# Masks off the TensorE products in two attentions, one statistics pass folded away, and the last bias moved to GpSimd

**Profile.** How to read it: one execution, slowest core, us unless ns; L and a number is a source line. 1 busy time by engine, 2 the same in 40 slices (tenths; PEclk the granted TensorE clock), 3 DMA queues, 4 the chain that set the end, 5 groups by cost and what they waited for, 6 DMA issues and landing times. The chain is left out here.

```text
span 3193.1 us, 58074 instructions
## 1 busy us (share of the span) xinstructions
PE 2496.9 (78%) x17785; PEld 1551.8 (49%) x17785; DVE 1968.6 (62%) x4503; ACT 991.2 (31%) x1746; POOL 1039.5 (33%) x1478
## 2 busy tenths in 40 slices
PE   4585999999999926696889499996376588898557
PEld 2253444444444414474666366664244466666335
DVE  5894666666666644355666566666687466666441
ACT  2222444444444402242222122221132133333222
POOL 3447888888888610001111000000245200000010
PEclk9796999999999958898999799998687799999878
DMA  2240111111111160000000100000122233333410
GB/s 64 79 90 26 46 42 42 44 43 42 42 42 42 35 186 4 14 0 22 1 0 0 43 1 0 0 0 1 31 66 76 75 114 114 114 115 113 133 40 26
DMA packets 101830, 157.10 MB, mean 49 GB/s; under 512 B 13528, under 2 KB 41232, under 8 KB 101232
## 3 DMA queue, kind: packets, MB, share of 16 engines
q1 hardware_dynamic: 95128, 145.30, 14.7%
q10 hardware_dynamic: 6624, 10.82, 1.2%
HBM read 99.59 MB, written 56.49 MB: 49 GB/s over the span
## 5 line engine op out<-in xcount | busy, mean ns | idle before, releaser
L708 POOL TENSOR_SCALAR one_hot<-places,slot 128x256 bf16<-128x256 f32 x512 | 460.8, 920 | 13.4 <-POOL slot L705 13.4
L784 DVE TENSOR_REDUCE maxima<-banks 128x1 f32<-128x384 f32 (+1 forms) x512 | 256.5, 522 | 214.2 <-PE banks L892 206.9
L1428 DVE SCALAR_TENSOR_TENSOR sums<-banks,gates_chunk,sums 128x128 f32<-128x128 f32 x800 | 224.2, 343 | 76.0 <-PE banks L1501 75.9
L1489 PE MATMUL banks<-xn_turned,w 128*128 (+1 forms) x400 | 209.7, 607 | 63.0 <-DVE w L1402 42.5
L2730 ACT ACTIVATE p_windowed<-banks 128x512 f32<-128x512 f32 (+1 forms) x256 | 146.4, 572 | 340.9 <-PE banks L2802 340.9
L1501 PEld LDWEIGHTS banks<-w,hidden 128*128 128x128 f32 x1600 | 207.5, 192 | 91.2 <-issue 80.1
L1393 POOL TENSOR_TENSOR x<-x,sums 128x512 f32 x16 | 20.3, 1269 | 625.9 <-DVE sums L1428 625.9
L1501 PE MATMUL banks<-w,hidden 128*128 128x128 f32 x1600 | 213.8, 277 | 5.7 <-DVE hidden L1411 4.4
L2683 DVE TENSOR_REDUCE maxima<-banks 128x2 f32<-128x512 f32 x192 | 132.1, 688 | 110.7 <-PE banks L2775 110.6
L1411 DVE SCALAR_TENSOR_TENSOR hidden<-banks,b,gelu 128x512 f32<-128x512 f32 x136 | 102.0, 751 | 131.1 <-ACT gelu L1467 131.1
L888 PE MATMUL banks<-k_stack,q_stack 72*128 72x384 bf16 (+1 forms) x512 | 157.7, 320 | 26.1 <-DVE q_stack L800 26.1
(11 more groups left out here) (421 smaller groups left out, 5739.2 us busy)
## 6 DMA issues: line engine op xcount, KB each, us to landing
head_sums<-sums SPq DMA_DIRECT2D x128, 256.0 KB, 2.0
q_stack<-q_parts SPq DMA_DIRECT2D x128, 144.0 KB
k_stack<-k_parts SPq DMA_DIRECT2D x128, 144.0 KB
value_sums<-head_sums SPq DMA_DIRECT2D x40, 256.0 KB
inverses<-inverse_denominators ACTq DMA_DIRECT2D x40, 256.0 KB
q_linear<-q_parts SPq DMA_DIRECT2D x64, 144.0 KB
k_linear<-k_parts SPq DMA_DIRECT2D x64, 144.0 KB
gates_by_unit<-turned_gates SPq DMA_DIRECT2D x32, 256.0 KB, 5.3
```

The lines of the kernel that those rows point to most:

```text
L708: ins = pool.tensor_scalar(hot[u][:, t], places[:], slot8[:, t:t + 1], None, ALU.is_equal)
L784: v.reduce_max(mx[:, 0, t:t + 1], ps[:, lo:hi], AX).then_inc(reduced.sem, 1)
L1428: ins = v.scalar_tensor_tensor(out=acc[:, u, t], in0=pr.ps[:, 4 + n % 2, t * D:(t + 1) * D], scalar=gc[:, u, t, e:e + 1], in1=acc[:, u, t] ...
L1489: mm = pe.matmul(h_ps(n), w1[:, i, 0:P], x, start=True, stop=True)
```

**Old kernel.**

| | before |
|---|---|
| time, median of 3 (lowest to highest) | 3190.68 us (3184.49 to 3193.01) |
| profiled execution, its time / its span | 3194.78 us / 3193.1 us |
| busy in the span: PE, DVE, ACT, POOL | 78%, 62%, 31%, 33% |
| mean granted TensorE clock | 0.904 of full speed |
| layer-0 attention, a 50 us slice (600 to 650): PE, DVE, POOL busy | 46.33, 33.29, 40.36 us |
| layer-3 projection, 2350 to 2400: PE, DVE, POOL busy | 35.96, 42.97, 24.60 us |
| layer-3 attention, 2600 to 2650: PE, DVE, POOL busy | 45.25, 32.53, 3.04 us |
| layer-3 attention, GpSimd memsets ahead of its first loads | 16 of 0.95 us each |

**Task.**

```python
# layer 0: 16 heads of 8 features; three softmaxes: a band, 256 chosen keys, the first 64 keys
band = jnp.abs(idx[:, None] - idx[None, :]) <= 128
attn = jnp.where(band[None, None], attn, -jnp.inf)
local_out = softmax(attn) @ v
out = (local_out + topk_out + global_out) / 3.0
...
# layer 3 (its input is already ln(x)); ffn = clip(x @ sign(w).T * scale + bias)
xn = _ln(x, g1, b1)
attn_out = _swa(xn, ...)      # softmax over the window of 128 keys up to the query
ssm_out = _linattn(xn, ...)   # causal linear attention
mixed = (attn_out + ssm_out) @ Wo + bo
x1 = x + mixed
h = _ln(x1, gm, bm)
return x1 + gelu(h @ W1 + b1m) @ W2 + b2m
```

**Patch.** In the layer-0 attention the mask product on the scores by query goes; VectorE adds the mask while it takes the maximum (one tensor_tensor_reduce instead of one reduce). In the layer-3 attention the mask product on the scores by key goes, and GpSimd zeroes the probabilities outside the window with affine_select; the value products of head n-1 move from behind key group 2 to behind key group 4. In both, less is zeroed before the first head, partly by VectorE, and loads are issued ahead of stores. The inner statistics stage goes: the normalised x has mean zero and variance var·rstd², so its second rstd is worked out in the statistics stage before, and the projection normalises x itself, with GpSimd keeping the copy. The mixing stage no longer adds the mixed result to x; in the MLP stage GpSimd adds x1 and the output bias to x, and the one-row bias products go. The L1 and L2 layers are untouched.

```diff
+                if twice:
+
+                    v.tensor_tensor(ssq[:], var[:], pr.rstd[:], ALU.mult).then_inc(dv, 1)
+                    v.wait_ge(dv, 2)
+                    v.tensor_tensor(ssq[:], ssq[:], pr.rstd[:], ALU.mult).then_inc(var_done, 1)
+                    v.wait_ge(std_done, 2)
...
-                for t in (*qst, *kst, *ksel, *kglob, *mrow, *v_loc, *v_top, *v_glob):
-                    pool.memset(t[:], 0.0).then_inc(zeroed, 1)
...
+                for u in range(SETS):
+                    for t in (qst[u], kst[u]):
+                        v.memset(t[2 * QR:MROW].bitcast(F32), 0.0).then_inc(rows_zeroed, 1)
...
-                        ps = take(n, G_LOC[t])
+                        hold(v, pr.gate_v, scored.sem, scored.at(n * NG + G_LOC[t]))
                         lo, hi = (P if t == 0 else 0), (2 * P if t == TPB - 1 else 3 * P)
-                        v.reduce_max(mx[:, 0, t:t + 1], ps[:, lo:hi], AX).then_inc(reduced.sem, 1)
+                        v.tensor_tensor_reduce(out=seen[:, t, lo:hi], in0=query_ps(G_LOC[t])[:, lo:hi],
+                                               in1=mask[:, lo:hi], scale=1.0, scalar=LOW, op0=ALU.add, op1=ALU.max,
+                                               accum_out=mx[:, 0, t:t + 1]).then_inc(reduced.sem, 1)
...
-                        pe.matmul(ps[:, lo:hi], qst[u][0:KQ, t * P:(t + 1) * P],
-                                  kst[u][0:KQ, (t - 1) * P + lo:(t - 1) * P + hi], start=True, stop=False)
-                        sides = slice(2 if lo else 0, 1 if hi == 2 * P else 3, 2)
-                        ends = lambda x: x[:, 0:3 * P].rearrange("p (b c) -> p b c", b=3)[:, sides]
-                        mm = pe.matmul(ends(ps), pr.idb[:], ends(mask[:]), start=False, stop=True)
+                        mm = pe.matmul(ps[:, lo:hi], qst[u][0:KQ, t * P:(t + 1) * P],
+                                       kst[u][0:KQ, (t - 1) * P + lo:(t - 1) * P + hi], start=True, stop=True)
...
-def l3_inner_statistics(pr):
...
+                def keep(k, u, j):
+                    hold(pool, pr.gate_p, xn_ready.sem, xn_ready.at(k))
+                    pool.tensor_copy(pr.x1[:, ds(k * CH, CH), :], xnc[:, u]).then_inc(x1_kept.sem, 1)
...
-                    v.sem_inc(pr.gate_v, 1)
-                    v.tensor_copy(xnc[:, u], pr.x1[:, ds(k * CH, CH), :]).then_inc(xn_ready.sem, 1)
-                    v.tensor_tensor(x2c[:, u], pr.x1[:, ds(k * CH, CH), :], bc(pr.mean2[:, ds(k * CH, CH)], D),
-                                    ALU.subtract).then_inc(x2_sub.sem, 1)
-                    v.wait_ge(x2_sub.sem, x2_sub.at(k))
-                    v.tensor_tensor(x2c[:, u], x2c[:, u], bc(pr.rstd2[:, ds(k * CH, CH)], D),
+                    v.wait_ge(x1_kept.sem, x1_kept.at(k - 2))
+                    v.tensor_tensor(xnc[:, u], pr.X[:, ds(k * CH, CH), :], bc(pr.mean[:, ds(k * CH, CH)], D),
+                                    ALU.subtract).then_inc(x1_sub.sem, 1)
+                    v.wait_ge(x1_sub.sem, x1_sub.at(k))
+                    v.tensor_tensor(xnc[:, u], xnc[:, u], bc(pr.rstd[:, ds(k * CH, CH)], D),
+                                    ALU.mult).then_inc(xn_ready.sem, 1)
+                    v.wait_ge(xn_ready.sem, xn_ready.at(k))
...
+                for t in (*v_win, *v_lin, *mrow):
+                    pool.memset(t[:], 0.0).then_inc(values_zeroed, 1)
...
+                def cut_windows(n, u):
+
+
+                    for half in range(2):
+                        hold(pool, pr.gate_p, exped.sem, exped.at(n * NW + 2 * half + 1))
+                        p = p_win[u][:, CH * half:CH * (half + 1)]
+                        pool.affine_select(p[:, :, 0:P], p[:, :, 0:P], [[0, CH], [1, P]], ALU.is_ge, 0.0,
+                                                   base=0, channel_multiplier=-1)
+                        later = CH - half
+                        pool.affine_select(p[:, 0:later, P:2 * P], p[:, 0:later, P:2 * P], [[0, later], [-1, P]],
+                                           ALU.is_gt, 0.0, base=0, channel_multiplier=1).then_inc(cut.sem, 1)
+
...
+                    exp(n, u, 2)
                     take(n - 1, 1 - u % 2, j)
-                    exp(n, u, 2)
...
-                            s = ps[:, i * 2 * P:i * 2 * P + w]
-                            pe.matmul(s, kst[u][0:KM, t * P:(t + 1) * P], qst[u][0:KM, t * P:t * P + w],
-                                      start=True, stop=False)
-                            mm = pe.matmul(s, pr.idb[:], mask_k[:, 0:w], start=False, stop=True)
+                            mm = pe.matmul(ps[:, i * 2 * P:i * 2 * P + w], kst[u][0:KM, t * P:(t + 1) * P],
+                                           qst[u][0:KM, t * P:t * P + w], start=True, stop=True)
...
-                    pe.wait_ge(exped.sem, exped.at(n * NW + NW - 1))
+                    pe.wait_ge(cut.sem, cut.at(n * 2 + 1))
...
-                        if g == NT2 and not (isinstance(n, int) and n == 0):
+                        if g == NW and not (isinstance(n, int) and n == 0):
                             values(n - 1, 1 - u % 2)
...
-                    x = pr.X[:, k * CH:(k + 1) * CH, :]
-                    v.tensor_tensor(x, x, m32[:, k % 2], ALU.add)
...
+                def part(k, u, j):
+                    x = pr.X[:, ds(k * CH, CH), :]
+                    pool.tensor_tensor(x, x, pr.x1[:, ds(k * CH, CH), :], ALU.add).then_inc(x1_added.sem, 1)
+                    hold(pool, pr.gate_p, x1_added.sem, x1_added.at(k))
+                    pool.tensor_tensor(x, x, b2[:].unsqueeze(1).broadcast_to([P, CH, D]), ALU.add)\
+                        .then_inc(biased.sem, 1)
...
+                    hold(v, pr.gate_v, biased.sem, biased.at(k))
...
-                            pe.matmul(s, hid[:, u, i, t * P:(t + 1) * P], w2[:, i], start=i == 0, stop=False)
-                        mm = pe.matmul(s, ones[:], b2[:], start=False, stop=True)
+                            mm = pe.matmul(s, hid[:, u, i, t * P:(t + 1) * P], w2[:, i], start=i == 0, stop=i == U - 1)
...
-                l3_inner_statistics(pr)
```

More of the change, by code:

```diff
@@ L171, in _, with statistics @@
                 sp.wait_ge(loaded, 48)
-def statistics(pr, norm=False, of=None):
+def statistics(pr, norm=False, of=None, twice=False):
     nc = pr.nc
@@ L236, in _ @@
                     v.reciprocal(pr.inorm[:], nrm[:])
+                if twice:
[3 more added lines that the diff above has]
+                    v.wait_ge(std_done, 2)
+                    v.reciprocal(pr.rstd2[:], nrm[:])
             @block.scalar
@@ L244, in _ @@
                     nc.scalar.activation(nrm[:], ssq[:], ACT.Sqrt).then_inc(std_done, 1)
+                if twice:
+                    act.wait_ge(var_done, 3)
+                    nc.scalar.activation(nrm[:], ssq[:], ACT.Sqrt, bias=eps[:]).then_inc(std_done, 1)
 def split_rows(pr, ctx, name):
@@ L613, in l0_attention @@
         mask = pr.sb(ctx, "band_mask", [P, 3 * P], BF16)
+        seen = pr.sb(ctx, "masked_scores", [P, TPB, 3 * P], BF16)
         mx = pr.sb(ctx, "maxima", [P, V3, TPB])
@@ L619, in l0_attention @@
         sums = [pr.sb(ctx, f"sums{u}", [P, CW]) for u in range(2)]
-        zeroed = pr.sem(ctx, "zeroed")
+        rows_zeroed = pr.sem(ctx, "rows_zeroed")
+        values_zeroed = pr.sem(ctx, "values_zeroed")
         consts = pr.sem(ctx, "consts")
@@ L639, in l0_attention @@
         CONSTS = 2 + SETS + 2 * 2
-        ZEROED = 2 * SETS + 2 * 3 + 4 + 2 * 2 + 2 * 2
+        ROWS = 2 * SETS + 2 * 2 + 4 * 2
+        VALUES = 3 * 2 + 2 * 2
         value_ps = pr.ps[:, 7]
@@ L676, in _ @@
                 for u in range(SETS):
+                    sp.wait_ge(rows_zeroed, 2 * (u + 1))
                     load(u, u)
@@ L679, in _ @@
                     for u in range(SETS):
+                        load(j * SETS + u + SETS, u)
                         store(j * SETS + u, u % 2)
-                        load(j * SETS + u + SETS, u)
                 for u in range(SETS):
@@ L688, in _ @@
             def _(pool):
-                for t in (*qst, *kst, *ksel, *kglob, *mrow, *v_loc, *v_top, *v_glob):
-                    pool.memset(t[:], 0.0).then_inc(zeroed, 1)
+                for t in (*v_loc, *v_glob, *mrow):
+                    pool.memset(t[:], 0.0).then_inc(values_zeroed, 1)
                 for u in range(2):
[L692 to L696, removed]
+                    pool.memset(p_loc[u][:, 0, 0:P], 0.0).then_inc(values_zeroed, 1)
+                    pool.memset(p_loc[u][:, TPB - 1, 2 * P:3 * P], 0.0).then_inc(values_zeroed, 1)
+                pool.wait_ge(values_zeroed, VALUES)
                 pool.wait_ge(consts, 16 * CONSTS)
+                pool.wait_ge(rows_zeroed, ROWS)
                 def one_hots(n, u, part):
@@ L761, in _ @@
                 v.sem_inc(reduced.sem, 4)
-                v.wait_ge(zeroed, ZEROED + 4)
+                for u in range(SETS):
+                    for t in (qst[u], kst[u]):
```

(98 more changed lines are left out.)

6 lines of the change are left out of this document (1 added, 5 removed).

**After the run.** Faster: a run takes 4.3% less time than it did.

The changed kernel takes 3051.39 us (median; 3048.35 to 3058.33) against 3189.05 us for the kernel before, measured beside it: a ratio of 0.957 (95% interval 0.956 to 0.959), 138 us less. The forecast was 3028 us, with 2985 to 3078 us as its range; the measured time lies within it. The profiled execution has a span of 3056.6 us, at a mean granted clock of 0.909.

The account below looks back on a forecast made before the run. TensorE's order of work was taken to bound both attentions. Gains of 70 + 16 + 25 + 10 + 32 - 5 + 12 + 3 = 163 us off 3191 gave 3028 us, range 2985 to 3078 us.

Parts of the forecast that it names:

- Moving the value products ahead of the transposes: Layer-3 attention: value products move ahead of the transposes of the maxima, which waited 51.4 us for VectorE; up to 0.8 us a head.
- The eight mask products: Layer-3 attention: eight mask products go, 0.8 us a head; VectorE then paces at 6.3 to 6.4 us; with the move 70 us.
- The shorter starts: Layer-3 start loses 16 GpSimd memsets of 0.95 us ahead of the first loads, 16 us; layer-0 start 10 us.
- Layer 0, 0.4 us a head: Layer-0 attention: 0.75 us of masks a head go, but VectorE's two-operand maxima get a little longer; 0.4 us a head, 25 us.
- The separate statistics stage: Inner statistics: eight chunks of 3.94 us, with the barrier 32 us, all on the path; the projection takes 5 us more.
- The mixing stage: Mixing stage: 3 us gained.
- The MLP, 12 us: MLP: loses 32 pairs of bias products at 0.4 to 0.48 us, 12 us.
- The way to a slower kernel: Layer 0: fused mask and maximum well over 1 us, VectorE over 14 us a head, kernel 3210 us; slower given 0.025.

**Why the prediction was right, and where its terms were wrong.**

The kernel became 138 us faster, 3051 us where 3028 us was forecast. The main cause is the layer-3 attention, 61 us: 44 us because each of its 64 heads takes 0.70 us less, and 19 us because the first head starts sooner, with some 1 us lost again at the end. Six versions of its heads show what the 0.70 us are made of; the kernel before and the change are two of them:

| us a head | value products behind key group 2 | behind key group 4 |
|---|---|---|
| mask as TensorE products | 7.47 (before) | 6.99 |
| GpSimd cuts the probabilities | 7.96 | 6.77 (the change) |
| mask left out | 6.85 | 6.77 |

The two parts of the change overlap. Moving the value products alone gives 0.48 us, leaving the mask out alone gives 0.62 us, and both together give 0.70 us; what comes second brings only 0.22 or 0.08 us. But a kernel that needs the mask and gives it to GpSimd without the move loses 0.49 us.

- **Moving the value products ahead of the transposes hides the wait for the maxima, up to 0.8 us a head.** Right in kind: alone the move takes 0.48 us off a head. The wait, 51.4 us in all, fell to 2.7 us, and with the masks kept TensorE was 98% busy. The move is also what makes the cut on GpSimd pay: with the cut and the old place the head takes 7.96 us and the kernel 3128 us. TensorE reaches the value products before GpSimd is done and stands there 0.43 us a head, and its wait for the maxima is 0.44 us longer, since VectorE's two small steps on the maxima take 0.83 us beside the cut instead of 0.39. With the cut left out as well, that order takes 6.85 us, so the cut itself cost 1.11 us there; in the new place it costs nothing (6.766 us without it, 6.767 us with it).
- **The eight mask products are 0.8 us of TensorE a head, and VectorE then paces at 6.3 to 6.4 us.** The first half was about right (TensorE's busy time fell by 0.84 us a head against the same order with masks, by 0.67 us against the kernel before), the second failed. The forecast counted 1.1 us a head for mask and move together, 70 us; measured are 0.70 us, 44 us. The failed step is VectorE's pace, which was VectorE's work of about 5 us and one round trip of the transposes, so some 1.4 us. The work was right, 4.9 us. But the transposes now stand behind the value products, and VectorE's wait for them, 0.75 us a head before, became 1.60 us; with 0.2 us of other gaps that makes 6.77 us. TensorE in turn waits for VectorE twice a head, 0.41 and 0.36 us. TensorE is 89% and VectorE 73% busy there, and leaving GpSimd's cut out changes nothing. That this ring of waits is what sets 6.77 us is read from the timeline and not shown. Taking the value products out of it did not give the 6.4 us that it would promise: without any mask and with the value products in the old place the head took 6.85 us, and VectorE waited 1.13 us a head for query scores that stand behind those products.
- **The shorter starts, 16 us in layer 3 and 10 us in layer 0.** Right: the first copies of the maxima come 18.7 and 9.6 us earlier.
- **Layer 0, 0.4 us a head out of 0.75 us of mask products.** Measured 0.28 us, some 16 to 18 us where 25 were forecast. The forecast laid the loss to a dearer VectorE operation, and that step failed. The fused one takes 523 ns against 522; the accumulator read of 83 ns behind it runs beside the next operation, and with plain maxima over bare scores VectorE was busy only 0.07 us a head less and the head only 0.05 us shorter. Instead, TensorE's busy time fell by less than the 0.75 us, by 0.6 us a head (from 12.24 to 11.65 us), and its idle time rose by 0.3 us a head, from 0.9 to 1.2. The two waits that grew make up that rise: for ScalarE's exponentials before the local scores by key, from 0.02 to 0.20 us a head, and for VectorE's maxima before the scores of the chosen keys, from 0.04 to 0.16 us. Which of them holds the head was not tried.
- **The separate statistics stage, 32 us, with 5 us back in the projection.** Right: 32.8 and 7.4 us. **The mixing stage, 3 us:** 2 us.
- **The MLP, 12 us.** Measured 24 us, so this term was mis-sized by half. The price of a bias pair was taken from its own busy time and the next start behind it, 0.41 to 0.48 us; its real price is what it adds to the spacing of the groups: 1.50 us a group with it and 0.93 (3.73/4) without, 0.57 us, 18 us for 32. The rest, 6 us, is laid to TensorE's granted clock, which had fallen to half in five of the eight chunks and no longer does after the first. With the bias products put back the stage took 26 us more and the half-speed stretches came back.
- **The way to a slower kernel, a fused mask and maximum of over 1 us.** Did not happen: it took 523 ns.

The total was off by 25 us of 163 and came that close partly by two errors of opposite sign: the heads of both attentions 34 us too much, the MLP 12 us too little. That is luck; the range was wide enough, though, to have held the time without it.

**What to carry to other kernels.**

Price work taken from one engine by the order that is left, not by its busy time: 0.84 us of TensorE work a head bought 0.22 us once the value products had moved, since each engine then waited for the other. Two changes that work on the same wait do not add up (0.48 and 0.62 us alone, 0.70 us together), so what each is worth depends on which comes first. Work handed to an engine that finishes it later needs its consumer moved later too, or it can cost more than it saves (1.11 us a head here). Count a small product by the spacing of its neighbours with and without it, and a small instruction behind another by whether the next one waits for it.

**What the runs showed of the hardware.**

- TensorE's granted clock in the MLP. Before, it fell from 2.4 to 1.2 GHz (1.0 to 0.5 in the record) around each of the five waits of about 2.4 us between chunks, and came back while the first products ran, which took 4.6 us instead of 3.6. In the changed kernel TensorE waits as long, 2.6 us, and does less in between (busy 64.4 of 81 us against 89.0 of 104), yet the clock stays full from the second chunk on. The Trainium skill ("TensorE: Matmul & The Clock Gate", "What's actually happening") says that a monitor sets the clock to half or full by how busy the engine has recently been. The trace agrees on the two levels. That less work in a chunk would keep the clock full was not to be read from that; the runs show that it hangs on the bias products (with them 0.64 in the slice after a wait, without them 1.00), not why.
- An accumulator output is a second instruction, and it costs almost nothing: each fused mask and maximum is followed by DVE_READ_ACCUMULATOR2_ANT, 83 ns, but the next operation starts 0.01 us after the read does (652.66 and 652.67 us), 0.49 us after the start of the fused one, where behind a plain maximum it starts 0.48 us after. The Trainium skill ("VectorE: DVE Perf Modes", "Two Vector instructions with no wait between them") says that an operation that also writes out its accumulator is two instructions. The trace agrees, and adds that the 83 ns of the second lie beside the next operation.
- VectorE's small step on the maxima next to GpSimd's cut. Its tensor_scalar on 8 elements took 329 ns in the changed kernel and 187 ns without the cut (groups by line, VectorE, 2500 to 2800 us, first the change, then the run with the mask left out and the value products in the new place):

```profile
L2674 DVE TENSOR_SCALAR max_rows<-maxima 128x8 bf16<-128x8 f32 x44 | 14.5, 329 | 1.5
```

```profile
L2660 DVE TENSOR_SCALAR max_rows<-maxima 128x8 bf16<-128x8 f32 x44 | 8.2, 187 | 1.5
```

It cost nothing there, since VectorE waits for the transposes right behind it: 1.62 us a head in the changed kernel, 1.77 us without the cut. With the value products in their old place TensorE waited for these steps, and there they cost time: the step above took 265 ns beside the cut and the scalar_tensor_tensor behind it 560 ns, against 187 and 198 ns in the same order without the cut, 0.44 us a head in all.
